# Reordering the last three layers of a four-layer kernel, and a blend term computed by VectorE instead of an identity product

**Trace summary.** How to read it: one execution, slowest core, us unless ns; L and a number is a source line. 1 busy time by engine, 2 the same in 40 slices (tenths; PEclk the granted TensorE clock), 3 DMA queues, 4 the chain that set the end, 5 groups by cost and what they waited for, 6 DMA issues and landing times.

```text
span 313.4 us, 3626 instructions; the slowest of 8 cores (309.4 to 313.4 us)
## 1 busy us (share of the span) xinstructions
PE 243.5 (78%) x1270; PEld 187.5 (60%) x1270; DVE 215.7 (69%) x581; ACT 114.3 (36%) x202; POOL 76.0 (24%) x68
## 2 busy tenths in 40 slices
PE   0997736699959999999997994893499979582625
PEld 0865524477637888988886892683247753361424
DVE  1599999957863366555765368557777399549696
ACT  0333632235413322432322245642675125942111
POOL 0019997300696000000000000001330000463260
PEclk9999985969969999999999998899579999967769
DMA  7995000000000300000000000000000000000000
GB/s 154 380 346 198 0 0 0 0 2 1 1 0 2 120 33 0 0 2 0 3 0 0 2 0 0 0 4 0 1 0 0 2 0 1 0 2 0 0 0 33
DMA packets 1890, 10.09 MB, mean 32 GB/s; under 512 B 336, under 2 KB 720, under 8 KB 1360
## 3 DMA queue, kind: packets, MB, share of 16 engines
q1 hardware_dynamic: 1872, 9.86, 9.7%
HBM read 9.59 MB, written 0.26 MB: 31 GB/s over the span
## 4 chain that ended last, share of the span: by engine, by line
PE 57%; DVE 31%; ACT 5%; issue 3%; DMA 2%; SPq 0%; DVEq 0%
PE bank L722 9%; PE bank L711 4%; PE bank L709 4%; PE bank L710 4%; PE bank L1073 3%; PE bank L423 3%; PE bank L506 3%; PE bank L443 2%; DVE SR L649 2%; DVE TOK L602 2%; DMA W<-pack_dram 2%; DVE SR L647 2%; PE bank L512 2%; PE bank L1523 2%; PE bank L1524 1%
## 5 line engine op out<-in xcount | busy, mean ns | idle before, releaser
L937 DVE TENSOR_TENSOR SR<-SR,bank 128x512 f32<-128x512 f32 x32 | 22.0, 687 | 34.9 <-ACT SR L851 32.2
L851 ACT ACTIVATE SR<-bank 128x512 f32<-128x512 f32 x32 | 19.1, 597 | 57.5 <-PE bank L711 52.4
L722 PEld LDWEIGHTS bank<-W,SR 128*128 128x128 f32 x256 | 32.7, 191 | 3.1 <-issue 1.2
L722 PE MATMUL bank<-W,SR 128*128 128x128 f32 x256 | 33.4, 275 | 0.0
L1471 POOL MEMSET W<- 1x512 f32 x2 | 1.0, 516 | 117.1 <-DVE TOK L1215 117.0
L709 PE MATMUL bank<-xl,w12h 128*128 128x512 f32 x64 | 27.9, 435 | 0.0
L711 PE MATMUL bank<-xh,w12h 128*128 128x512 f32 x64 | 25.4, 397 | 0.0
L506 PE MATMUL bank<-SR,W 128*128 128x512 f32 x16 | 11.5, 811 | 17.6 <-DVE SR L658 17.6
L710 PE MATMUL bank<-xh,w12l 128*128 128x512 f32 x64 | 25.0, 390 | 0.0
L864 DVE SCALAR_TENSOR_TENSOR TOK<-bank,ROUTE,TOK 128x128 f32<-128x128 f32 x64 | 18.0, 344 | 3.5 <-PE bank L722 3.4
L443 PEld LDWEIGHTS bank<-W,SR 128*128 128x128 f32 x96 | 13.4, 157 | 10.4 <-issue 9.1
(11 more groups left out here) (395 smaller groups left out, 613.6 us busy)
## 6 DMA issues: line engine op xcount, KB each, us to landing
W<-pack_dram SPq DMA_DIRECT2D x1, 3072.0 KB, 24.7
W<-pack_dram SPq DMA_DIRECT2D x1, 1546.5 KB, 16.4
TOK<-ints_dram SPq DMA_DIRECT2D x1, 1152.0 KB, 6.3
TOK<-tok_dram SPq DMA_DIRECT2D x2, 512.0 KB, 7.6
TOK<-tok_dram SPq DMA_DIRECT2D x1, 1024.0 KB, 10.8
W<-pack_dram SPq DMA_DIRECT2D x1, 581.5 KB, 8.0
SIN<-phase_dram SPq DMA_DIRECT2D x1, 512.0 KB, 10.8
ROWS<-rows_dram SPq DMA_DIRECT2D x1, 323.0 KB, 12.5
```

The costliest lines, as they stand in the source:

```text
L722: p = pe.matmul(blk(bank[6 + m % 2], i), blk(gt[k % 3], i), w("w3", 256 * (m % E) + 128 * c, 256 * (m % E) + 128 * c + 128), start=(c == 0 ...
L851: act.activation(sil[c], bank[2 + 2 * c][:], ACT.Silu).then_inc(act_done, step(ma, f"sil.{k}"))
L937: dve.tensor_tensor(gt[k % 3], sil[c], bank[3 + 2 * c][:], ALU.mult).then_inc(dve_done, step(md, f"gated.{k}"))
```

**Starting point.**

| | before |
|---|---|
| median of 3 runs | 316.08 us (315.89 to 316.95) |
| the profiled execution's own time | 315.16 us |
| its span, slowest core | 313.4 us |
| spans of the 8 cores | 309.4 to 313.4 us |
| TensorE busy | 243.5 us, 78% |
| VectorE busy | 215.7 us, 69% |
| ScalarE busy | 114.3 us, 36% |
| GpSimd busy | 76.0 us, 24% |
| granted TensorE clock, the 8 cores | 0.902 to 0.918 of full |

**Task.**

```python
h = layernorm(xn) * ln_g + ln_b
mixed = conv3(h, mix_w) + mix_b                 # along the tokens
u = tanh(mixed @ Wi + bi)
g = sigmoid(mixed @ Wg + bg)
y = (select * states) @ Wso + bso               # states: a scan over the tokens
out = (g * y + (1.0 - g) * u) @ Wout + bout
```

**Patch.** In layer 1 the key and value products go ahead of the query's, two down products go ahead of the 128 x 129 product, and tile 0's norm for layer 2 (`state_norm`) goes ahead of tile 1's update. In layer 2 the norm is split by tile, tile 0's transposes and first two gate/up pairs go to the front, and NEGI's product is gone: VectorE forms `(g2 - 1) * u`, with `g2 = tanh(./2)`, in place, and the product with Wout takes weights of -0.5 Wout. In layer 3 tile 0's normalised values are made by ScalarE, the quantization goes ahead of two sums on VectorE, `xqt` ahead of the Sin group on ScalarE, and the Newton root from VectorE to GpSimd (`gate_root`), which runs three steps of it. Banks are handed round to allow this. The core of the diff, with the step lists and the changes of banks left out:

```diff
-            pe.matmul(bank[2][:], w("l1_WqT"), xn[1], start=True, stop=True).then_inc(pe_done, step(ap, "q.1"))
             for h in range(2):
-                if h:
-                    pe.wait_ge(act_done, done(aa, "high.1"))
-                    pe.wait_ge(dve_done, done(ad, "low.1"))
                 for i in (2 * h, 2 * h + 1):
-                    m = pe.matmul(bank[(3, 1)[h]][:, 256 * (i % 2):256 * (i % 2) + 256], blk(xn[1], i), WKV, start=True, stop=True)
+                    m = pe.matmul(bank[3 - h][:, 256 * (i % 2):256 * (i % 2) + 256], blk(xn[1], i), WKV, start=True, stop=True)
                 m.then_inc(pe_done, step(ap, f"kv.{h}"))
+            pe.wait_ge(act_done, done(aa, "high.1"))
+            pe.wait_ge(dve_done, done(ad, "low.1"))
+            pe.matmul(bank[1][:], w("l1_WqT"), xn[1], start=True, stop=True).then_inc(pe_done, step(ap, "q.1"))
             up(2, 0)
+            pe.wait_ge(dve_done, done(ad, "kvb.0"))
+            for c in range(2):
+                ffn_down(pe, ap, ad, 1, 0, c, bank[3], c == 0, False)
             up(0, 1)
...
-                ffn_down(pe, ap, ad, 1, 0, c, bank[3], c == 0, c == 2)
+            ffn_down(pe, ap, ad, 1, 0, 2, bank[3], False, True)
             pe.wait_ge(dve_done, done(ad, "m"))
+            pe.wait_ge(dve_done, done(ad, "q2.1"))
             context(0)
             up(1, 1)
-            pe.wait_ge(dve_done, done(ad, "fh0.1"))
+            ffn_down(pe, ap, ad, 1, 1, 0, bank[0], True, False)
             up(2, 1)
             pe.wait_ge(dve_done, done(ad, "fh1.1"))
             context(1)
-            for c in range(3):
-                ffn_down(pe, ap, ad, 1, 1, c, bank[5], c == 0, c == 2)
+            for c in (1, 2):
+                ffn_down(pe, ap, ad, 1, 1, c, bank[0], False, c == 2)
...
-            act.wait_ge(pe_done, done(ap, "q.1"))
-            act.activation(rq[1], bank[2][:], ACT.Relu, bias=NBQ, scale=-1.0).then_inc(act_done, step(aa, "rq.1"))
             for h in range(2):
                 act.wait_ge(dve_done, done(ad, f"kvb.{h}"))
                 act.activation(halves_of(rk[1], h), qpos(1)[:, 2 * h:2 * h + 2, :], ACT.Relu, scale=-1.0).then_inc(act_done, step(aa, f"rk.1.{h}"))
-            query(1)
+            act.wait_ge(pe_done, done(ap, "q.1"))
+            act.activation(rq[1], bank[1][:], ACT.Relu, bias=NBQ, scale=-1.0).then_inc(act_done, step(aa, "rq.1"))
             features(1, 0)
             features(1, 1)
+            query(1)
...
             update(0)
+            context(0)
             gated(1, 1)
-            context(0)
             gated(2, 1)
+            state_norm(dve, ad, 0)
             update(1)
             context(1)
+
+        def state_norm(dve, V, t):
+
+            def count(inst, name):
+                inst.then_inc(dve_done, step(V, name))
+            p = f"s{t}"
+            dve.wait_ge(dve_done, done(ad, f"x.{t}"))
+            statistics_of(dve, V, p + "bn", t)
+            for _ in spread_steps(dve, V, p, slice(4 * t, 4 * t + 4), mean_t(t), None):
+                pass
+            b, q = RT[:, 7, 0:4], RT[:, 6, 0:8]
+            count(dve.tensor_tensor(b, RT[:, 4, 0:4], RT[:, 5, 0:4], ALU.add), p + "b")
+            dve.wait_ge(dve_done, done(V, p + "b"))
+            count(dve.tensor_scalar(q[:, 0:4], b, 128.0 * EPS, None, ALU.add), p + "q1")
+            count(dve.tensor_scalar(q[:, 4:8], b, 1.0 + EPS, 128.0 * EPS * EPS, ALU.mult, ALU.add), p + "q")
+            for _ in root_steps(dve, V, p, q, RY[:, 8 * t:8 * t + 8], 8):
+                pass
+            dve.wait_ge(dve_done, done(V, p + "y2"))
+            count(dve.scalar_tensor_tensor(nb_t(t), mean_t(t), -1.0, r1_t(t), ALU.mult, ALU.mult), p + "nb")
         MIXG, CONST = FOLD2[:, 0:3], FOLD2[:, 3:4]
...
             def state_out(t):
                 pe.wait_ge(act_done, done(ba, f"st.{t}"))
-                pe.wait_ge(act_done, done(ba, f"u.{t}"))
                 pe.wait_ge(pool_done, done(bl, "ones33.1"))
-                pe.matmul(bank[Y2[t]][:], NEGI[:], u2[t], start=True, stop=False)
                 pe.wait_ge(dve_done, done(bd, f"ss.{t}"))
-                pe.matmul(bank[Y2[t]][:], w("l2_Wso", p=33), ss2[t][0:33, :], start=False, stop=True).then_inc(pe_done, step(bp, f"y.{t}"))
+                pe.matmul(bank[Y2[t]][:], w("l2_Wso", p=33), ss2[t][0:33, :], start=True, stop=True).then_inc(pe_done, step(bp, f"y.{t}"))
...
+            def turned(t):
+                pe.wait_ge(act_done, done(ba, f"xn.{t}"))
+                transposes(pe, bp, f"tn.{t}", lambda i: blk(XNT, 4 * t + i), bank[TN[t]])
+
+            turned(0)
+            pe.wait_ge(dve_done, done(bd, "low.0"))
+            up(0, 0)
+            up(1, 0)
             for t in range(2):
                 pe.wait_ge(dve_done, done(bd, f"h.{t}"))
-                transposes(pe, bp, f"th.{t}", lambda i: blk(XHT[t], i), bank[t])
+                transposes(pe, bp, f"th.{t}", lambda i: blk(XHT[t], i), bank[TH[t]])
             states(0)
             project(0)
-            for t in range(2):
-                pe.wait_ge(act_done, done(ba, f"xn.{t}"))
-                transposes(pe, bp, f"tn.{t}", lambda i: blk(XNT, 4 * t + i), bank[2 + t])
             states(1)
+            pe.wait_ge(dve_done, done(bd, "fh0.0"))
+            turned(1)
             project(1)
-            pe.wait_ge(dve_done, done(bd, "low.0"))
-            up(0, 0)
             pe.wait_ge(dve_done, done(bd, "low.1"))
-            up(1, 0)
             state_out(0)
             up(2, 0)
             up(0, 1)
             pe.wait_ge(act_done, done(ba, "u.1"))
-            out_of(0, u2[0], w("l2_Wout"), True, False, "ou.0")
+            pe.wait_ge(dve_done, done(bd, "au.0"))
+            out_of(0, u2[0], WOUTN[:], True, False, "ou.0")
             for c in range(3):
...
-            out_of(1, u2[1], w("l2_Wout"), True, False, "ou.1")
+            pe.wait_ge(dve_done, done(bd, "au.1"))
+            out_of(1, u2[1], WOUTN[:], True, False, "ou.1")
             for c in range(2):
...
             normalised(0)
+            high(0)
+            ffn_scalar(act, bp, ba, bd, 2, 0, 0)
             first_tap(0)
             edges(1)
             first_tap(1)
             edges(0)
+            ffn_scalar(act, bp, ba, bd, 2, 1, 0)
             normalised(1)
             states(0)
             gates(0)
-            high(0)
             high(1)
             states(1)
             gates(1)
-            for t in range(2):
-                for c in range(3):
-                    ffn_scalar(act, bp, ba, bd, 2, c, t)
+            for c, t in ((2, 0), (0, 1), (1, 1), (2, 1)):
+                ffn_scalar(act, bp, ba, bd, 2, c, t)
...
+            def rest(t):
+
+                dve.wait_ge(act_done, done(ba, f"g.{t}"))
+                count(dve.scalar_tensor_tensor(u2[t], g2[t], 1.0, u2[t], ALU.subtract, ALU.mult), f"au.{t}")
+
...
+            low_half(0)
             normalise(dve, bd, "h.0", 0, XHT[0], mean_t(0), r2_t(0))
-            count(dve.scalar_tensor_tensor(nb, mean, -1.0, RY[:, 0:8], ALU.mult, ALU.mult), "nb")
+            state_norm(dve, bd, 1)
             normalise(dve, bd, "h.1", 1, XHT[1], mean_t(1), r2_t(1))
+            gated(0, 0)
             taps(0)
             taps(1)
             scan(0)
-            low_half(0)
+            gated(1, 0)
             low_half(1)
+            rest(0)
             scan(1)
-            gated(0, 0)
-            gated(1, 0)
+            rest(1)
             gate(0)
             gated(2, 0)
...
             pe.wait_ge(act_done, done(ca, "th.0"))
             project("kv", "l3_Wkv", 1, bank[5][:])
+            pe.wait_ge(dve_done, done(cd, "as"))
+            pe.wait_ge(pool_done, done(cl, "x_out"))
+            transposes(pe, cp, "trq", lambda i: blk(xq3, i), bank[3])
             pe.wait_ge(act_done, done(ca, "bh"))
             for i in range(4):
                 m = pe.matmul(bank[7][:, i:i + 1], blk(bhs3[0:64, :], i), smalls[0:64, 16:17], start=True, stop=True)
             m.then_inc(pe_done, step(cp, "bz"))
-            pe.wait_ge(dve_done, done(cd, "as"))
-            pe.wait_ge(pool_done, done(cl, "x_out"))
-            transposes(pe, cp, "trq", lambda i: blk(xq3, i), bank[3])
             pe.wait_ge(act_done, done(ca, "xqt"))
             gate_up(0)
-            pe.wait_ge(act_done, done(ca, "vgs.1"))
-            gate_up(1)
+            pe.wait_ge(act_done, done(ca, "bwt"))
             pe.wait_ge(dve_done, done(cd, "gcum"))
             for i in range(4):
                 m = pe.matmul(bank[7][:, 8 + i:9 + i], blk(GC, i), w("ident", 0, 1), start=True, stop=True)
             m.then_inc(pe_done, step(cp, "gcol"))
+            gate_up(1)
             pe.wait_ge(dve_done, done(cd, "w.0"))
...
-            pe.wait_ge(dve_done, done(cd, "gq"))
-            pe.wait_ge(act_done, done(ca, "bwt"))
+            pe.wait_ge(act_done, done(ca, "gcol"))
             pe.wait_ge(dve_done, done(cd, "ksum"))
...
+            act.wait_ge(dve_done, done(cd, "nb"))
+            for i in range(4):
```

(136 more changed lines are left out.)

20 lines of the change are left out of this document (5 added, 15 removed), and 42 rows, old and new, of the table ORDER.

**After the run.** Faster: a run takes 1.7% less time than it did.

| | before | after |
|---|---|---|
| median | 316.36 us (315.89 to 316.95, 4 runs) | 310.88 us (310.69 to 311.58, 4 runs) |
| ratio after to before | | 0.983, 95% interval 0.9805 to 0.9854 |
| profiled execution's own time | 315.16 us | 311.58 us |
| its span, slowest core | 313.4 us | 309.8 us |
| spans of the 8 cores | 309.4 to 313.4 us | 304.5 to 309.8 us |

The kernel is 5.5 us faster, where 14 were forecast. In some executions of every kernel here the cores of one die ran at a lower granted clock and took longer (the kernel before then 320 us and more instead of 312.66 to 316.95), and all ratios leave these executions out. The slowest core is core 7 in the trace of before and core 6 in that of after, and they reach the changed part at different times, so the two traces are compared by stages.

The account below looks back on a forecast made before the run. In the last three layers TensorE and VectorE take turns, so the prediction counted work slid under the other engine: 2 + 6 + 6 = 14 us off 316.1 gives 302 us, range 296 to 310.

Parts of the forecast that it names:

- 2 us in layer 1: Layer 1 hand-over: 128 x 129 product stops waiting for query work, two down products run before it; estimated gain 2 us.
- 6 in layer 2: Layer 2: moved TensorE work, no identity product, higher clock, less about 1 us for VectorE; update at 254.92 6 us earlier.
- 6 in layer 3: Layer 3: root on GpSimd, and VectorE's 3.86 us wait for the gate sum filled with products; 6 us less.
- 4.3 for the three together: Layer 2, TensorE: two gate/up pairs and tile 0's transposes into idle time, about 2.3 us; identity product gone, 2 us.
- The clock term: Layer 2, 9.1 us at granted clock 0.69: TensorE busy before should hold the higher clock, worth up to 2.8 us.
- a little: Layer 1: tile 0's new norm on VectorE delays tile 1's update a little; no separate size given.
- forecast at 8 us for 16 steps: Layer 3: root's 16 dependent steps on GpSimd take an estimated 8 us, ending just before the blend needs them.
- the feared delay: Layer 3, slower case: GpSimd's root takes twice its estimate or more, holding up the blend and what follows by 9 us.

**Why the prediction was wrong.**

The forecast was 302 us, by 2 us in layer 1, 6 in layer 2 and 6 in layer 3. The measured time is 310.88 us, against 316.36 for the kernel before. The direction was right, and so was the largest gain in layer 2; the size was not. By medians of the 8 cores, from tile 1's transposes to its update in layer 1 the kernel lost 1.4 us where 2 were to be gained, layer 2 up to tile 1's update gained 3.6 of 6, and layer 3 gained 2.2 of 6.

**The main cause of the gain** is less TensorE work in front of layer 2's last update. Between the first state product and that update the time fell from 28.67 to 23.48 us, 5.2 us, where the whole changed part gained 4.4. With the identity product put back alone that stretch is 1.9 us longer. With the first two gate/up pairs put back alone it is 3.4 us longer, of which 1.9 is their own time and 1.5 a wait of their late gated product, which the kernel before did not have. Tile 0's transposes, which moved with the pairs, are another 0.6. That makes 4.4 us, and TensorE's part of the stretch did fall by 4.4 (27.75 to 23.37); the prediction had 4.3 for the three together, so this term was right. The other 0.8 us was not in the prediction: the update no longer stands behind tile 0's normalised values on VectorE, which ScalarE makes now.

**The clock term failed.** The prediction said that a TensorE kept busy ahead of the projections would hold the higher clock, worth up to 2.8 us. On the slowest core the 9.1 us from the first state product went at a granted clock of 0.69 before and 0.68 after, and the first product took 2.02 us on every core of both. The median of the cores rose from 0.69 to 0.75, an estimated 0.5 us (0.06 x 9.1), but not by the early pairs: with them put back it was 0.74, and the first projections were no slower. The early pairs leave a gap: on the slowest core TensorE waits 2.21 and 1.57 us for VectorE just ahead of that product, and the pairs themselves ran at half clock (0.43 us a step instead of 0.23). The Trainium skill (TensorE: Matmul & The Clock Gate, The HAM clock gate) has the throttled state as the default, released by activity. The trace agrees: behind these waits TensorE stood at the 1.2 GHz level, where the second product took 1.92 us, and the same product for the other tile, after 5 us of work without a gap, took 1.02 us.

**Layer 1 gained 0.6 of its 2 us, and the norm took more than that.** The prediction had 2 us from key and value ahead of the query and two down products ahead of the 128 x 129 product, and put the delay by the norm at "a little". The last gated product of the layer ends 18.94 us behind tile 1's transposes before and 18.98 after (medians of the 8 cores), and the 128 x 129 product itself 1.1 us later than before: key and value now go first and at half clock throughout, 3.78 us instead of 2.45 on the slowest cores. The norm set ahead of the update then delays the update by 2.0 us: with the norm moved behind the update alone, the update came 2.0 us earlier, which is 0.6 earlier than in the kernel before. That delay is not a loss by itself, as the first state product of layer 2 then came 3.3 us later.

**The price that the prediction left out is GpSimd.** The change fills VectorE's waits with work, and GpSimd had been running in those waits. Two products ahead of layer 3's last scans take 1.76 and 1.74 us instead of 0.69 each, and a two-column operation 1.11 instead of 0.23. With GpSimd's operations cut to 16 columns these three are back at 0.71, 0.69 and 0.23 us, and the stretch from layer 2's last update to layer 3's first gated product takes 27.59 us, where the changed kernel takes 30.56 on the cores with the highest clock and the kernel before took 32.97. Without GpSimd's price that stretch alone gives 5.4 of the 6 us forecast in layer 3; with it, 2.4. The stretch up to layer 2's first state product is 1.6 us shorter with the short operations, which is all that it had grown. The Trainium skill (SBUF — State Buffer, Who interferes with whom) says that VectorE shares a pair of ports with GpSimd, that an operation with two SBUF inputs, or a tensor_scalar in a two-port mode, contends with GpSimd for it, and that the second to start waits for the whole of the first. This trace agrees for the two products, which read two SBUF tiles each: the first starts 0.50 us behind one of GpSimd's operations, and they end 0.55 us behind the ends of two of them. The two-column operation is a tensor_scalar and ends 0.02 us behind the third; in which mode it ran no run shows. That port is the mechanism by the page; the runs show the cost, that it comes from GpSimd's operations and that it goes with their length.

**The root on GpSimd** was forecast at 8 us for 16 steps and took 5.6, and the blend that needs it starts 5 us after its end, so the feared delay did not come. But it was also held to be much of a 6 us gain. With the root back on VectorE alone the last layer takes 1.0 us more on the three cores with the highest clock, 1.6 by the medians of all eight, and the kernel took 312.76 us. It costs in another place: GpSimd's two additions to x come behind the root, at 288.68 to 291.85 us on core 1, where VectorE quantizes (one operation 1.30 us instead of 0.53, another 0.78 instead of 0.19). The tail behind the fourth gated product is 18.1 us instead of 16.7. With the root on VectorE it is 16.7 again, but the four gated products ahead of it then take 5.9 us instead of 4.7, so that 0.2 us is left. And with the additions cut to 16 columns the tail stayed at 18.1 on six of eight cores, as TensorE did its last products there at a granted clock of 0.50 to 0.59. So the tail is no pure gain to be had back from GpSimd.

**The slowest core** loses to the clock what others keep. At the start of layer 3 the same three products stand on TensorE of every core. Its timeline on core 1, then on core 6:

```profile
255.48 1.13 PE L1527 MATMUL bank<-XS,W 128*128 128x512 f32 x2 [0.69 <-ACT XS L1628]
256.45 1.02 PE L1528 MATMUL bank<-XS,W 128*128 128x512 f32 x2
257.30 1.02 PE L1531 MATMUL bank<-XS,W 128*128 128x512 f32 x2
```

```profile
252.72 2.07 PE L1527 MATMUL bank<-XS,W 128*128 128x512 f32 x2 [0.69 <-ACT XS L1628]
254.58 1.91 PE L1528 MATMUL bank<-XS,W 128*128 128x512 f32 x2
256.29 1.91 PE L1531 MATMUL bank<-XS,W 128*128 128x512 f32 x2
```

The second core is at 1.2 GHz, and needs 33.59 us from layer 2's last update to layer 3's first gated product, where the first needs 30.58; its span is 309.8 us against 307.9. What decides between them stays open: the idle time ahead of the transposes is 1.79 us on both. In the trace of before that wait was 1.05 us on every core, the first product took 1.12 or 1.13 us on every core, and no core exceeded 33.00 us there.

**What to carry to other kernels.**

An engine's idle time on the critical path may be what lets a neighbour work undisturbed: before filling a wait of VectorE, look at what GpSimd does in it, and count the held operations at GpSimd's length. Work taken off TensorE where it is busy without a gap paid its full step here (0.95 us a product), even though VectorE took it over. A term for a higher clock needs a row that shows the clock behind such a wait; here TensorE was at 1.2 GHz behind waits of 2.21 and 1.57 us although work had been put ahead of them.

**What the runs showed of the hardware.**

VectorE operations of 128 x 2 and 128 x 4 elements, 0.16 to 0.23 us when GpSimd is idle, took 0.6 to 1.3 us when they started beside one of GpSimd's 512-column operations. A 512-column scan that started ahead of such an operation kept its 1.25 us while GpSimd's took 2.15; one that started 0.1 us behind took 2.24 (both in the kernel before, core 7). Both sides pay: GpSimd's own took 1.71, 1.71 and 1.59 us there, and 1.26, 1.26 and 1.27 beside the root's small operations. A chain of dependent four-column operations on GpSimd advanced by 0.28 us a step when nothing held it (0.20 to 0.24 us each), against some 0.2 us a step on VectorE. With the root put back, two cores of a die had a granted clock of 0.81 in layer 2 and the other two of that die 1.00, over the same 16 us.
